# Reordered TensorE steps, LayerNorm by tile and a VectorE-only end in an attention and feed-forward layer

## The chip, the cores and the metric

The kernel runs on the 8 cores of one Trainium2 chip, two of the 16 batches on each core, with no exchange between cores. The time is the device time in microseconds (us) of the slowest core. A core has five engines with a queue of instructions each: TensorE (PE in the profile, its weight loads PEld), VectorE (DVE), ScalarE (ACT), GpSimd (POOL) and SyncE (SP). Each works its queue in order; between engines only semaphores order anything.

## The reference

For each batch `x` and `ctx` are 256 x 256. With 16 heads of 16 columns, keys and values both `ctx`, and a window of 64 positions to either side:

```
s = (LN(x)_h @ ctx_h.T) / 4, -inf where |i - j| > 64
x1 = x + concat_h(softmax(s) @ ctx_h) @ Wp.T + b
x2 = LN(x1)
out = x1 + (silu(x2 @ Wg.T) * (x2 @ Wu.T)) @ Wd.T
```

The weights of the second half are integers from -127 to 127 divided by 127; the hidden width is 768. All is float32.

## The kernel before

Every order is written out by hand: one list of calls for each engine, and each call begins with the semaphore waits that it needs. A position of a batch lies in one of two tiles of 128 rows, so a core has four tiles: 0 and 1 of batch 0, 2 and 3 of batch 1.

**Attention** goes in 8 groups of 4 heads, groups 0 to 3 for batch 0, 4 to 7 for batch 1. In step k TensorE computes the scores of group k (`scores`, L606, with masks added by matmuls), VectorE takes the negated row maxima of it (`max_inner`, `max_outer`), TensorE turns these (`neg_turn`, L659), VectorE copies them as float16 (`neg_copy`, L445). One step later TensorE computes the transposed scores with the maxima subtracted, two heads at a time (`scoresT`, L679), ScalarE takes the exponential (`exps`), GpSimd clears what is outside the window (`mask`), and three steps later TensorE sums the values, with a column of ones for the denominators (`sum_heads`, L702). ScalarE copies the sums to SBUF (`heads_copy`, L333). All this stands in the loop over k at L804 to L828. Group 7 is masked before the exponential (`masksT`) and not by GpSimd.

**From heads to x1.** When a batch's four groups are copied, `heads_turn(i)` (L722) transposes tile i's four 128 x 128 pieces on TensorE; `divide(i)` (L452) on VectorE takes the reciprocals of the denominators and multiplies; `y_turn(i)` (L735) transposes the result in two pieces, a copy brings it to SBUF (`yT_copy`: VectorE for tiles 0 and 1 together, ScalarE for 2 and 3), `project(i)` (L742) multiplies with Wp, and `residual1(i)` (L459) on VectorE adds x and takes the statistics for the second LayerNorm. Tiles 0 and 1 go through this inside steps 6 and 7, tiles 2 and 3 after the last `sum_heads`.

**Second LayerNorm**, by batch: `spread2(b)` (L466) on VectorE makes the variances of both tiles, `root2(b)` (L280) on GpSimd the power -1/2, `norm2(b)` (L473) on VectorE normalises both tiles, `x2_turn(b)` (L755) transposes them, ScalarE rounds to float16 (`x2_high`), VectorE takes what the rounding left (`x2_low`). Matmuls run on both parts.

**Feed-forward** goes in 13 units: 6 blocks of 128 hidden columns for each batch, the last block of batch 1 in two halves of 128 positions (units 11 and 12). For each unit TensorE does gate and up (`gate_up`, L762), ScalarE the silu (`silu`), VectorE the product (`hidden`, L483, into `hf`), ScalarE the rounded part (`hidden_high`, into `hh`), GpSimd (batch 0) or VectorE (batch 1, `hidden_low`, L492) the rest (`hl`), and three units later TensorE multiplies both with Wd (`down`, L782). `residual2(i)` (L501) on VectorE makes the output tile, which SyncE stores.

**PSUM banks** are dealt out by hand (L187 to L206): tile 2's and 3's transposed heads, transposed y, projection and down result lie in banks SUMS and STS[2].

TensorE's order at the place of the change, steps 6 and 7 and after (L812 to L848), in its own words:

```
if k == G - 1: y_turn(0); y_turn(1)
sum_heads(k - 3); scoresT(k - 1, 0)
if k == G - 2: heads_turn(0)
neg_turn(k); scoresT(k - 1, 1)
if k == G - 2: heads_turn(1)
```

behind which come `sum_heads(5)`, the last `masksT`, `scoresT(7, 0)` and `(7, 1)` with `project(0)` and `project(1)` between, `sum_heads(6)`, `sum_heads(7)`, `heads_turn(2)`, `heads_turn(3)`, `x2_turn(0)`, `y_turn(2)`, `y_turn(3)`, `project(2)`, `gate_up(0)`.

## Time and profile before

| what | us |
|---|---|
| three runs | 75.43, 74.34, 74.58; median 74.58 |
| the profiled execution | 75.14 |
| span of its slowest core (first to last instruction) | 73.6 |
| spans of the eight cores | 72.1 to 73.6 |
| TensorE busy in that span | 60.9 (83%), 944 matmuls |
| VectorE busy | 45.8 (62%) |
| ScalarE busy | 38.2 (52%) |
| GpSimd busy | 33.3 (45%) |

The profiled execution took 1.5 us more than its span, for what lies before the first and behind the last instruction. A busy TensorE isn't TensorE at its peak, since matmuls overlap and their ends are modelled; its idle pieces are what the timeline shows in brackets behind an instruction, with what ended them. L12 is line 12 of the kernel before; a line can be that of a helper, as `psum L693` for the first four matmuls of every `scoresT`.

### The profile page before, as it was taken

How to read it: one execution, taken by the hardware profiler on the slowest of the kernel's cores; microseconds unless marked ns; L12 is line 12 of the kernel's file. 1: busy time of each engine (PE TensorE's matmuls, PEld its weight loads, DVE VectorE, ACT ScalarE, POOL GpSimd, SP SyncE). 2: the span in 40 equal slices, each digit the busy share in tenths (PEclk: the TensorE clock that was granted, in tenths of full speed). 3: DMA queues.
4: the chain of work that ended last, by engine and by line, in shares of the span. 5: the costliest groups of instructions: out<-in, count | busy, mean ns of one | idle time of the engine just before them, and what ended most of it. 6: DMA issues, size and time to landing. Idle time of an engine off the chain costs nothing.

```text
span 73.6 us, 2663 instructions; the slowest of 8 cores (72.1 to 73.6 us)
## 1 busy us (share of the span) xinstructions
PE 60.9 (83%) x944; PEld 44.5 (60%) x944; DVE 45.8 (62%) x109; ACT 38.2 (52%) x89; POOL 33.3 (45%) x68
## 2 busy tenths in 40 slices
PE   0899079959779999998798899678998999999830
PEld 0898067636455757465464566365886878889500
DVE  0717989988964767575593405667483962668760
ACT  3503999564446564645505654577127284465600
POOL 4800054596989597969293840120007273300000
PEclk9999999999999999999999999999999999999999
DMA  0395000046043524444342500000000000002203
GB/s 0 75 340 156 0 0 9 0 93 124 9 58 58 77 35 50 70 39 77 31 76 25 91 0 0 0 0 0 9 0 0 0 0 0 4 9 71 76 20 122
DMA packets 2317, 3.32 MB, mean 45 GB/s; under 512 B 256, under 2 KB 1664, under 8 KB 2304
## 3 DMA queue, kind: packets, MB, share of 16 engines
q0 software_dynamic: 864, 1.18, 11.6%
q1 hardware_dynamic: 1440, 1.97, 9.4%
q8 instruction: 8, 0.13, 0.7%
q14 instruction: 5, 0.04, 0.3%
HBM read 3.80 MB, written 0.52 MB: 59 GB/s over the span
## 4 chain that ended last, share of the span: by engine, by line
PE 63%; DVE 10%; issue 9%; DMA 6%; ACT 5%; POOL 1%; DVEq 1%; ACTq 0%; POOLq 0%
PE psum L778 14%; PE psum L717 7%; PE psum L791 6%; DMA X<-x 6%; PE psum L752 5%; PE psum L601 5%; PE psum L693 4%; PE psum L641 3%; PE psum L635 3%; PE psum L622 3%; PE psum L697 3%; PE psum L668 2%; PE psum L732 2%; PE psum L738 1%; ACT probs L331 1%
## 5 line engine op out<-in xcount | busy, mean ns | idle before, releaser
L331 ACT ACTIVATE probs<-psum 128x384 f32<-128x384 f32 x32 | 14.0, 488 | 6.9 <-PE psum L697 6.8
L274 POOL TENSOR_SCALAR_AFFINE_SELECT probs<-probs 128x256 f32<-128x256 f32 (+2 forms) x32 | 14.2, 477 | 5.7 <-ACT probs L331 5.7
L442 DVE TENSOR_REDUCE neg<-psum 128x4 f32<-128x768 f32 x8 | 7.7, 956 | 2.6 <-PE psum L642 2.3
L297 POOL TENSOR_TENSOR hl<-hf,hh 128x256 f16<-128x256 f32 x6 | 4.0, 669 | 10.4 <-DVE var L471 7.4
L351 ACT ACTIVATE gs<-psum 128x256 f32<-128x256 f32 (+1 forms) x13 | 4.8, 366 | 7.2 <-PE psum L778 6.9
L489 DVE SCALAR_TENSOR_TENSOR hf<-psum,gs 128x256 f32<-128x256 f32 (+1 forms) x13 | 5.1, 402 | 4.2 <-ACT gs L351 4.1
L335 ACT ACTIVATE heads<-psum 128x256 f32<-128x256 f32 x8 | 3.1, 383 | 8.5 <-PE psum L717 8.5
L798 PE MATMUL psum<-ident 128*128 128x128 f32 x32 | 5.6, 345 | 2.2 <-POOL ident L231 2.2
L717 PE MATMUL psum<-probs,vals 128*32 128x192 f32 x128 | 6.7, 330 | 0.8 <-issue 0.4
L693 PE MATMUL psum<-negT,pick 64*128 64x192 f16 x64 | 6.0, 247 | 0.8 <-ACT probs L331 0.6
L798 PEld LDWEIGHTS psum<-ident 128*128 128x128 f32 x32 | 5.2, 255 | 2.2 <-issue 2.1
L791 PE MATMUL psum<-wdT,hh 128*128 128x256 f16 x24 | 5.9, 272 | 0.7 <-issue 0.3
L356 ACT ACTIVATE hh<-hf 128x256 f16<-128x256 f32 (+1 forms) x13 | 5.1, 394 | 1.9 <-DVE hf L489 1.9
L778 PE MATMUL psum<-xl,wgT 128*128 128x256 f16 (+1 forms) x26 | 6.1, 264 | 0.0
L778 PE MATMUL psum<-xh,wgT 128*128 128x256 f16 (+1 forms) x26 | 6.1, 264 | 0.0
L778 PE MATMUL psum<-xl,wuT 128*128 128x256 f16 (+1 forms) x26 | 6.1, 265 | 0.0
L778 PE MATMUL psum<-xh,wuT 128*128 128x256 f16 (+1 forms) x26 | 6.1, 264 | 0.0
L791 PE MATMUL psum<-wdT,hl 128*128 128x256 f16 x24 | 5.9, 272 | 0.0
L431 DVE COPY stack<-psum 128x1024 f16<-128x1024 f16 x6 | 4.1, 688 | 2.7 <-PE psum L601 2.7
L697 PE MATMUL psum<-stack 64*128 64x192 f16 x64 | 5.5, 242 | 0.0
L438 DVE TENSOR_REDUCE neg<-psum 128x4 f32<-128x512 f32 x8 | 5.4, 680 | 0.0
L407 DVE TENSOR_SCALAR xn<-X,mv,rstd 128x256 f32<-128x256 f32 x8 | 3.8, 501 | 2.4 <-POOL rstd L283 2.2
(96 smaller groups left out, 150.1 us busy)
## 6 DMA issues: line engine op xcount, KB each, us to landing
X<-x SPq DMA_DIRECT2D x2, 256.0 KB, 4.6
ctxs<-ctx SPq DMA_DIRECT2D x2, 256.0 KB, 4.8
out<-yo SPq DMA_DIRECT2D x4, 128.0 KB, 1.9
wgT<-wg POOLq DMA_DIRECT2D x2, 192.0 KB, 3.4
wuT<-wu POOLq DMA_DIRECT2D x2, 192.0 KB, 3.4
wdT<-wd POOLq DMA_DIRECT2D x2, 192.0 KB, 3.5
wpT<-wp SPq DMA_DIRECT2D x1, 256.0 KB, 3.4
bias_all<-bias SPq DMA_DIRECT2D x1, 128.0 KB, 4.1
```

The lines of the kernel that those rows point to most:

```text
L274: nc.gpsimd.affine_select(out=p, in_=p, compare_op=ALU.is_ge, fill=0.0, base=base, pattern=[[0, size], [step, n]], channel_multiplier=cm). ...
L331: nc.scalar.activation(probs[:, n], bank_st(n)[:, 0:2 * BAND], ACT.Exp, scale=DH ** -0.5).then_inc(s_P, 1)
L356: nc.scalar.activation(hh[:, b, j, lo:hi], hf[:, n % GU_BUF, lo:hi], ACT.Copy).then_inc(s_hh, 1)
L438: nc.vector.tensor_reduce(max_into(g, 0), bank_outer.rearrange("p (c j k) -> p c j k", c=2, j=2), AX_X, ALU.max, negate=True).then_inc(s_m ...
L442: nc.vector.tensor_reduce(max_into(g, 1), psum[:, INNER:INNER + 2, 0:2 * BAND].rearrange("p c (j k) -> p c j k", j=2), AX_X, ALU.max, nega ...
L489: nc.vector.scalar_tensor_tensor(out=hf[:, n % GU_BUF, lo:hi], in0=bank_gu(n)[:, T + lo:T + hi], scalar=WSCALE * HSCALE, in1=gs[:, n % GU_ ...
L693: mm(bank_st(n + c)[:, q * BAND:(q + 1) * BAND], pick[rows(c), j], negT[rows(c), g % 2, q * WINDOW:q * WINDOW + BAND], start=q == 0 and no ...
L697: last = mm(bank_st(n + c)[:, q * BAND:(q + 1) * BAND], k_of(g, c, j)[:, q * P:(q + 1) * P], q_of(g, c, j)[:, q * WINDOW:q * WINDOW + BAND ...
L717: last = mm(psum[VW * r:VW * (r + 1), bank_sums(g), q * WINDOW:q * WINDOW + BAND], vals[:, b * QT + q, h0 + r, :], probs[:, GROUP * g + r, ...
L778: last = mm(bank_gu(n)[:, half * T + lo:half * T + hi], w[:, u, j * P:(j + 1) * P], part[:, b, u, lo:hi], start=u == 0 and v == 0, stop=u ...
L791: last = mm(bank_down(b * QT + q), part[:, b, j, q * P:(q + 1) * P], wdT[:, j, :], start=j == 0 and v == 0 and (b == 1 or q == 0), stop=j ...
L798: mm(psum[:, SUMS, 0:P], ident[:], ident[:], start=True, stop=True)
```

## The change

TensorE: in step 2 `scoresT(1, 1)` is issued ahead of `neg_turn(2)`. In step 6 `neg_turn(6)` and `scoresT(5, 1)` come first and `heads_turn(0)` last; `heads_turn(1)` moves into step 7, behind `scores(7)`; `y_turn(0)` and `y_turn(1)` move behind step 7, with one `masksT` behind them and ahead of `sum_heads(5)`. Batch 1's heads are transposed group by group for both tiles (`heads_turn1`): groups 4 and 5 behind one wait, 6 and 7 behind a wait each. `x2_turn` goes by tile, with `y_turn(2)` and `y_turn(3)` behind the first and the second. The banks of tiles 2 and 3 are exchanged to suit.

VectorE: `divide(0)` moves behind `neg_copy(6)`, `divide(1)` into step 7 ahead of `neg_copy(7)`. LN2 of batch 0 goes by tile: `spread2` and `norm2` of tile 0 and 1 apart, the divisions of tiles 2 and 3 between. ScalarE copies `yT(2)` ahead of `x2_high(0)`. GpSimd takes two powers for batch 0. For units 11 and 12 VectorE computes `hh` and `hf` from PSUM and then `hl`; ScalarE does no `hidden_high` for them, `hidden_low(10)` comes ahead of unit 11's products, and `down` of these units waits for `hh` first and for `hl` ahead of its second matmul.

```diff
         def bank_heads(i):
-            return psum[:, (TURN, TURN, SUMS, STS[2])[i], :]
+            return psum[:, (TURN, TURN, STS[2], STS[1])[i], :]
...
-                def root2(b):
-                    t = slice(b * QT, (b + 1) * QT)
-                    pool.wait_ge(s_va2, b + 1)
-                    nc.gpsimd.tensor_tensor(rstd2[:, t], var2[:, t], neghalf[:], ALU.pow).then_inc(s_rs2, 1)
+                def root2(t, n):
+                    pool.wait_ge(s_va2, n)
+                    nc.gpsimd.tensor_tensor(rstd2[:, t], var2[:, t], neghalf[:, 0:t.stop - t.start], ALU.pow).then_inc(s_rs2, 1)
...
-                root2(0)
+                root2(slice(0, 1), 1)
+                root2(slice(1, 2), 2)
...
+                yT_copy(2)
                 x2_high(0)
-                yT_copy(2)
                 yT_copy(3)
                 for n in range(NU):
                     silu(n)
-                    if 1 <= n < NU - 1:
+                    if 1 <= n <= NU - QT:
                         hidden_high(n - 1)
...
-                for n in range(NU - 2, NU):
-                    hidden_high(n)
...
+                def hidden_halves(n):
+                    b, j, lo, hi = UNITS[n]
+                    dve.wait_ge(s_gs, n + 1)
+                    dve.wait_ge(s_hl[b], n - GU_BUF - b * HT + 1)
+                    for dst, done in ((hh[:, b, j, lo:hi], s_hh), (hf[:, n % GU_BUF, lo:hi], s_h)):
+                        nc.vector.scalar_tensor_tensor(out=dst, in0=bank_gu(n)[:, T + lo:T + hi], scalar=WSCALE * HSCALE,
+                                                       in1=gs[:, n % GU_BUF, lo:hi], op0=ALU.mult, op1=ALU.mult).then_inc(done, 1)
+                    dve.wait_ge(s_h, n + 1)
+                    hidden_low(n)
...
+                    if g == G - 1:
+                        divide(1)
+                    neg_copy(g)
                     if g == G - 2:
                         divide(0)
-                    neg_copy(g)
-                    if g == G - 2:
-                        divide(1)
                 yT_copy()
                 residual1(0)
+                spread2(slice(0, 1))
                 residual1(1)
-                spread2(0)
+                spread2(slice(1, 2))
                 norm2(0)
                 divide(2)
+                norm2(1)
                 divide(3)
                 x2_low(0)
                 residual1(2)
                 for n in range(NU):
-                    hidden(n)
+                    if n < NU - QT:
+                        hidden(n)
                     if HT < n < NU - 1:
                         hidden_low(n - 1)
+                    if n >= NU - QT:
+                        hidden_halves(n)
...
+                def heads_turn1():
+                    pe.wait_ge(s_P, B * HEADS)
+                    for gi in range(NG):
+                        if gi != 1:
+                            pe.wait_ge(s_ho, NG + max(gi, 1) + 1)
+                        for i in range(QT, NT):
+                            last = head_turn(i, gi)
+                            if gi == NG - 1:
+                                last.then_inc(s_hT, 1)
...
                 def down(n):
                     b, j, lo, hi = UNITS[n]
-                    pe.wait_ge(s_hl[b], n - b * HT + 1)
+                    if n < NU - QT:
+                        pe.wait_ge(s_hl[b], n - b * HT + 1)
+                    else:
+                        pe.wait_ge(s_hh, n + 1)
...
                     for q in range(lo // P, hi // P):
                         for v, part in enumerate((hh, hl)):
+                            if n >= NU - QT and v == 1:
+                                pe.wait_ge(s_hl[b], n - b * HT + 1)
...
                     if k == G - 1:
-                        y_turn(0)
-                        y_turn(1)
+                        heads_turn(1)
                     if k >= 3:
                         sum_heads(k - 3)
                     scoresT(k - 1, 0)
                     if 1 < k and k + 2 < G:
                         turn_parts(k + 2)
-                    if k == 1:
-                        scoresT(0, 1)
+                    if k in (1, 2):
+                        scoresT(k - 1, 1)
+                    neg_turn(k)
+                    if k > 2:
+                        scoresT(k - 1, 1)
                     if k == G - 2:
                         heads_turn(0)
-                    neg_turn(k)
-                    if k > 1:
-                        scoresT(k - 1, 1)
-                    if k == G - 2:
-                        heads_turn(1)
+                y_turn(0)
+                y_turn(1)
+                masksT(LAST)
                 sum_heads(G - 3)
-                masksT(LAST)
...
-                heads_turn(2)
-                heads_turn(3)
-                x2_turn(0)
+                heads_turn1()
+                x2_turn(0, 0)
                 y_turn(2)
+                x2_turn(0, 1)
                 y_turn(3)
                 project(2)
```

## Rows read from the trace of the kernel before

**Rows 1.** Chain that ended last: shares of the span by engine.

```profile
PE 63%; DVE 10%; issue 9%; DMA 6%; ACT 5%; POOL 1%; DVEq 1%; ACTq 0%; POOLq 0%
```

**Rows 2.** Busy us by stage: window, length, PE, PEld, DVE, ACT, POOL (instructions), clock, DMA.

```profile
21.70:33.60 11.90, 11.64 (x280) 7.42 (x280) 8.09 (x14) 6.39 (x15) 10.00 (x20) 1.00 0.44 64
...
33.60:42.30 8.70, 7.40 (x110) 4.68 (x106) 4.78 (x11) 4.42 (x11) 5.86 (x15) 1.00 0.36 53
...
45.60:51.90 6.30, 4.86 (x53) 3.39 (x53) 3.86 (x13) 3.62 (x9) 0.72 (x1) 1.00 0.00 0
...
51.90:67.00 15.10, 14.80 (x129) 12.52 (x128) 9.25 (x26) 7.18 (x22) 4.60 (x7) 1.00 0.01 4
```

**Rows 3.** Timeline, step 2: start, us, engine, line, [idle before <-what ended it].

```profile
19.57 0.27 PE L668 MATMUL psum<-ident,neg 128*66 128x128 f32 x1 [0.41 <-DVE neg L438]
...
19.89 0.34 PE L693 MATMUL psum<-negT,pick 64*128 64x192 f16 x4
...
20.32 0.30 PE L622 MATMUL psum<-masks,ident_b 64*64 64x256 bf16 x4
```

**Rows 4.** Timeline, steps 6 and 7.

```profile
33.85 0.38 ACT L335 ACTIVATE heads<-psum 128x256 f32<-128x256 f32 x1 [0.96 <-PE psum L717]
...
34.45 0.42 PEld L732 LDWEIGHTS psum<-ident,heads 128*128 128x128 f32 x4 [0.51 <-issue]
...
34.48 0.63 PE L732 MATMUL psum<-ident,heads 128*128 128x128 f32 x4 [0.31 <-ACT heads L335]
...
35.21 0.26 DVE L454 RECIPROCAL inv<-psum 128x16 f32<-128x16 f32 x1 [1.01 <-PE psum L732]
...
35.57 0.42 DVE L456 TENSOR_TENSOR y<-psum,inv 128x256 f32<-128x256 f32 x1
...
36.15 0.63 PE L732 MATMUL psum<-ident,heads 128*128 128x128 f32 x4 [0.38 <-DVE y L456]
...
39.88 0.27 PE L668 MATMUL psum<-ident,neg 128*66 128x128 f32 x1 [0.21 <-ACT heads L335]
...
41.16 0.86 PE L717 MATMUL psum<-probs,vals 128*32 128x192 f32 x16 [0.27 <-POOL probs L274]
```

**Rows 5.** Timeline, from the last heads to the last projections.

```profile
47.27 0.38 ACT L335 ACTIVATE heads<-psum 128x256 f32<-128x256 f32 x1 [0.27 <-PE psum L717]
...
47.55 0.72 POOL L283 TENSOR_TENSOR rstd<-var,neghalf 128x2 f32<-128x2 f32 x1 [4.32 <-DVE var L471]
...
47.95 1.06 PE L732 MATMUL psum<-ident,heads 128*128 128x128 f32 x8 [0.81 <-ACT heads L335]
...
50.08 0.43 DVE L456 TENSOR_TENSOR y<-psum,inv 128x256 f32<-128x256 f32 x1
...
50.46 0.38 ACT L339 ACTIVATE yT<-psum 128x256 f32<-128x256 f32 x1
...
50.65 0.41 PE L738 MATMUL psum<-ident,y 128*128 128x128 f32 x2 [0.28 <-DVE y L456]
...
50.99 1.10 PE L752 MATMUL psum<-wpT,yT 128*128 128x256 f32 x4
```

**Rows 6.** Timeline, the last two half units.

```profile
68.56 0.42 DVE L495 TENSOR_TENSOR hl<-hf,hh 128x256 f16<-128x256 f32 x1
...
69.18 0.29 DVE L489 SCALAR_TENSOR_TENSOR hf<-psum,gs 128x128 f32<-128x128 f32 x1 [0.20 <-ACT gs L351]
...
69.97 0.29 DVE L495 TENSOR_TENSOR hl<-hf,hh 128x128 f16<-128x128 f32 x1 [0.30 <-ACT hh L356]
...
70.41 0.27 PE L791 MATMUL psum<-wdT,hh 128*128 128x256 f16 x1 [0.22 <-DVE hl L495]
...
70.52 0.27 PE L791 MATMUL psum<-wdT,hl 128*128 128x256 f16 x1
```

**Rows 7.** Timeline, VectorE: two products in one row, nothing awaited between.

```profile
57.98 0.74 DVE L489 SCALAR_TENSOR_TENSOR hf<-psum,gs 128x256 f32<-128x256 f32 x2
```

**Rows 8.** The page's DMA queues: packets, MB, share of 16 engines.

```profile
q8 instruction: 8, 0.13, 0.7%
```

More of the change, by code:

```diff
@@ L464, in residual1, with spread2, norm2 @@
                     nc.vector.bn_stats(st2[:, i, :], X[:, i, :]).then_inc(s_st2, 1)
-                def spread2(b):
-                    t = slice(b * QT, (b + 1) * QT)
-                    for i in range(b * QT, (b + 1) * QT):
+                def spread2(t):
+                    for i in range(t.start, t.stop):
                         variance(i, st2, mv2, s_st2, s_mv2)
-                    dve.wait_ge(s_mv2, (b + 1) * QT)
+                    dve.wait_ge(s_mv2, t.stop)
                     nc.vector.tensor_scalar(var2[:, t], mv2[:, t, 1], EPS, None, ALU.add).then_inc(s_va2, 1)
-                def norm2(b):
-                    dve.wait_ge(s_rs2, b + 1)
-                    for i in range(b * QT, (b + 1) * QT):
-                        norm(i, mv2, rstd2, xn2, s_xn2)
+                def norm2(i):
+                    dve.wait_ge(s_rs2, min(i, QT) + 1)
+                    norm(i, mv2, rstd2, xn2, s_xn2)
                 def x2_low(b):
@@ L566, in _ @@
                         residual2(n - HT - 2)
-                for n in range(NU - 2, NU):
-                    hidden_low(n)
                 residual2(2)
@@ L574, in _ @@
                 mm = nc.tensor.matmul
-                def turn(dst, src, b, u):
-                    for q in range(QT):
-                        last = nc.tensor.transpose(dst[:, q * P:(q + 1) * P], src[:, b * QT + q, u * P:(u + 1) * P], ident[:])
-                    return last
                 def turn_parts(g):
@@ L720, in sum_heads, with head_turn @@
                     last.then_inc(s_av, 1)
+                def head_turn(i, gi):
+                    b, q = divmod(i, QT)
+                    return nc.tensor.transpose(bank_heads(i)[:, gi * P:(gi + 1) * P], heads[:, b * NG + gi, q * P:(q + 1) * P], ident[:])
                 def heads_turn(i):
[L723 to L724 removed]
+                    pe.wait_ge(s_ho, NG)
                     if i == 0:
                         pe.wait_ge(s_stack, G - 2)
[L727 removed]
+                    else:
                         pe.wait_ge(s_y, 1)
[L729 to L730 removed]
                     for gi in range(NG):
[L732 removed]
+                        last = head_turn(i, gi)
                     last.then_inc(s_hT, 1)
+                def heads_turn1():
[4 more added lines that the diff above has]
+                        for i in range(QT, NT):
+                            last = head_turn(i, gi)
+                            if gi == NG - 1:
+                                last.then_inc(s_hT, 1)
                 def y_turn(i):
@@ L753, in project, with x2_turn @@
                     last.then_inc(s_pr, 1)
-                def x2_turn(b):
-                    pe.wait_ge(s_xn2, (b + 1) * QT)
-                    if b == 0:
+                def x2_turn(b, q):
+                    pe.wait_ge(s_xn2, b * QT + q + 1)
+                    if b == 0 and q == 0:
                         pe.wait_ge(s_yc0, 1)
                     for u in range(DT):
-                        turn(bank_x2(b, u), xn2, b, u).then_inc(s_x2T, 1)
+                        last = nc.tensor.transpose(bank_x2(b, u)[:, q * P:(q + 1) * P], xn2[:, b * QT + q, u * P:(u + 1) * P], ident[:])
+                        if q == QT - 1:
+                            last.then_inc(s_x2T, 1)
                 def gate_up(n):
@@ L852, in _ @@
                     if n == HT - 2:
-                        x2_turn(1)
+                        x2_turn(1, 0)
+                        x2_turn(1, 1)
                     down(n - 3)
```

20 lines of the change are left out of this document (8 added, 12 removed).

## The prediction, made before the changed kernel ran

> **What bounds the kernel now.** I read the page first, then the busy time by stage, then the timeline around each place that the change touches. All times are positions in the span of the profiled execution, in us, on its slowest core; TensorE's granted clock is 1.00 in every stage, the upper of its two levels [rows 2]. The page has the chain that ended last on TensorE for 63% of the span [rows 1]: this is a kernel of TensorE's order, and time is won only where TensorE stands idle on that chain. The stages tell where that is [rows 2]: in steps 3 to 5 (21.7 to 33.6) it is busy 11.64 of 11.90 us and in the feed-forward stretch (51.9 to 67.0) 14.80 of 15.10, and there is nothing to win; in steps 6 and 7 and their end (33.6 to 42.3) it is idle 8.70 - 7.40 = 1.30 us; between the last scores and the feed-forward part (45.6 to 51.9) 6.30 - 4.86 = 1.44 us. A third idle piece is in step 2, 0.41 us ahead of the turn of the maxima [rows 3]. The fourth place is the end, where ScalarE, VectorE and TensorE take turns on the last half unit [rows 6].
>
> **Step 2 (scoresT(1, 1) ahead of neg_turn(2)): -0.40 us.** neg_turn(2) starts at 19.57 after 0.41 us of idle time, which VectorE's outer maxima end [rows 3]. The eight matmuls of scoresT(1, 1) do not need these maxima. They run from 19.89 to the next step's masks at 20.32, so 0.43 us [rows 3]. Moved ahead, they fill 19.16 to 19.59, neg_turn(2) starts 0.02 later than now, and scores(3) starts straight behind it: 0.41 - 0.02, taken as 0.40. TensorE is busy nearly throughout from there to step 6 [rows 2], so I carry all of it. Bounds: 0.41 (the whole idle piece) and 0 (if neg_copy(2), which stays where it is on VectorE, holds TensorE further on by as much). I take nearly the upper end: the copy's first reader, scoresT(2, 0), stands behind all of scores(3) and a heads' sum.
>
> **Steps 6 and 7 (bank-0 transposes and the copies around them): -0.70 us.** The matmuls are the same; I count idle pieces. Now: 0.31 before heads_turn(0), which waits for ScalarE's copy of group 3 (ending 33.85 + 0.38 = 34.23); 0.38 before heads_turn(1), which waits for VectorE's divide(0); 0.21 before neg_turn(7), behind the copy of group 4; 0.27 before the heads' sum of group 5 at 41.16 [rows 4]. The profile names GpSimd's mask there, but the masks that this sum awaits were done with the step before; what its wait list has beside them is neg_copy(7), which follows neg_turn(7). That makes 1.17 of the stage's 1.30 [rows 2]; the 0.13 left I put before the two y_turns, behind divide(1).
> After, in the same order. neg_turn(6) is now first behind scoresT(5, 0); it needs the same copy of group 3, and maxima that end as late, so the 0.31 stays. scoresT(5, 1) follows without a wait, so that heads_turn(0) starts about 35.23 instead of 34.48, and its result reaches VectorE 0.73 later (34.48 to 35.21 [rows 4]), at 35.96. divide(0) takes 35.57 + 0.42 - 35.21 = 0.78, so it ends at 36.74, and TensorE sees that 0.15 later (35.99 to 36.15). Scores(7) stands between and keeps TensorE busy from about 35.78 to 36.77. So heads_turn(1) waits 0.12 instead of 0.38. The two y_turns are moved behind scoresT(6, 1), near 40, where divide(1) is long done: their 0.13 goes. In their new place they stand between neg_turn(7) and the sum of group 5, and give neg_copy(7) the time that TensorE now spends idle: the 0.27 goes. (divide(1) now stands ahead of neg_copy(7) on VectorE, 0.78, and starts when the maxima of step 7 end, near 38.3; so both are over before the sum, near 40.6.) The 0.21 before neg_turn(7) stays, since the copy of group 4 still follows its sum. Left: 0.31 + 0.12 + 0.21 = 0.64 of 1.30, so about 0.66 is won; adding up the starts of the moved pieces gave me 0.78, and I take 0.70. What is queued behind the new wait of heads_turn(1) is the sum of group 4, then ScalarE's copy of it and neg_turn(7): each 0.1 us more there is 0.1 us more at the end. Bounds: 0.35 (heads_turn(1) waits as long as now) and 0.97 (all of 1.30 but the 0.31 that the copy sets, and 0.02).
>
> **Batch 1's heads by group, LN2 by tile: -0.58 us.** Now eight transposes start at 47.95, 0.15 to 0.30 after the copy of the last group (47.27 + 0.38 = 47.65) and after 0.81 us of idle time [rows 5]. Six of the eight need only earlier groups and move into that gap; two are left behind the last copy. Those start at 47.80. A transpose takes 0.42 / 4 = 0.11, so from the start of the last of four (34.48 + 3 x 0.11 = 34.81) to the reciprocal (35.21) it is 0.40 [rows 4], and divide(2) can start at 48.20. On VectorE the first tile's norm is by then done: its statistics come from project(0), which stands a masked scoresT ahead of project(1), and GpSimd's power for it is over before the second one starts, where the only one starts now, at 47.55 [rows 5]. From 48.20 VectorE's queue is divide(2), norm2(1), divide(3). divide(2) ends at 48.98. An instruction that needs nothing from the one ahead starts before that one has ended: two full-width products, 0.42 each like their neighbours [rows 4, 6], take 0.74 together, so 0.32 from start to start [rows 7]. So norm2(1) starts at 48.90, the reciprocal of tile 3 at 49.22, its product at 49.58, and it ends at 50.00, against 50.08 + 0.43 = 50.51 now [rows 5]: 0.51 earlier. One wait more goes: project(2) starts at 50.99 because ScalarE's copy of yT(2) ends at 50.46 + 0.38 = 50.84 [rows 5]. That copy now stands ahead of the x2 copies, and y_turn(2) starts 0.14 after divide(2), at 49.12, so the copy is over at about 50.0. y_turn(3) starts 0.14 behind its product, now (50.65) as then (50.14 to 50.15), and project(2) follows its two transposes by some 0.25 (an estimate: 2 x 0.11 and a start): 50.41 against 50.99, hence 0.58. gate_up(0) needs the low halves of x2; by the same steps these end about 51.15, and gate_up(0) comes about 51.35, so they are hidden, by 0.2 us only. The extra small instructions (one power on GpSimd, one addition on VectorE) fall between project(0) and project(1), where VectorE waits for TensorE. Two powers instead of one cost nothing as long as the second, 47.55 to 48.27, is done before 48.90. Bounds: 0.81 (all the idle time before the eight transposes) and 0.15 (if the low halves come half a us late).
>
> **The last two half units on VectorE: +0.33 us.** ScalarE's rounding (hh) of units 11 and 12 goes, with two hand-overs; VectorE gets two products more, from PSUM, and does hh, hf and hl itself. In the old order the product of unit 11 ran ahead of hl(10). Now hl(10), which starts at 68.56 because it needs ScalarE's hh(10), stands first in the queue [rows 6]. An instruction starts about 0.10 before the end of the one ahead where it awaits nothing [rows 7], so half-width ones of 0.29 [rows 6] every 0.20; where one awaits a semaphore of its own engine it is 0.10 from end to start (35.21 + 0.26 to 35.57 [rows 4]), and I take 0.17 for hl, which awaits two. The starts are then: hh(11) 68.89, hf(11) 69.09, hl(11) 69.55, hh(12) 69.75, hf(12) 69.95, hl(12) 70.41, ending 70.70. Now hl(12) starts at 69.97 and ends at 70.26 [rows 6]. That is 0.44 later. TensorE gives 0.11 back, the distance of the last two matmuls [rows 6], since the one with hh has run by then. So 0.33 is lost. The unit of cover is gone here: nothing else runs at the end, so all of it counts. Bounds: 0.24 gained (if hl(10) weren't in the way, hh and hf of unit 12 would start at 69.18, as the product does now [rows 6], and hl(12) would end at 70.13) and 0.65 lost (no overlap at all on VectorE).
> A rule of the Trainium skill speaks against this step: VectorE: DVE Perf Modes, section The DRAIN you can't avoid, has a VectorE instruction start only when the pipe of the one ahead is empty, though it lets one that isn't held start earlier. By it the four overlaps of about 0.1 in this list would go and the tail would lose some 0.73. The rows say otherwise: 0.32 from start to start where one lasts 0.42 [rows 7].
>
> **The sum.** 0.40 + 0.70 + 0.58 - 0.33 = 1.35 us. The profiled execution took 75.14 (span 73.6 and 1.5 around it) and would take 73.8; it lies 0.56 above the median of the runs shown, 74.58, so the median would come to 73.2. 2% of 74.58 is 1.49 us, which is about what a measurement of this kernel can tell from no change: the forecast is just inside that.
>
> **The rivals.**
> *The tail costs nothing.* If VectorE takes hh(11) while it would have waited for hh(10), or the half products are cheaper to write as f16, the tail gains up to 0.24 instead: 1.92 us in all, 72.7. For it: one hand-over each way less. Against it: hl(10) at 68.56 is ahead in program order. Chance 0.13.
> *The idle time of steps 6 and 7 only moves.* heads_turn(0) comes 0.75 later than now, and with it divide(0); if neg_copy(6), which is put ahead of divide(0), delays it by another 0.4, heads_turn(1) waits as now and so does all behind it: 0.15 won instead of 0.70, so 73.8. For it: VectorE gives TensorE work and TensorE gives it back four times in two steps. Against it: scores(7) gives a us of cover. Chance 0.16.
> *LN2's hand-overs take the gain of the heads.* x2_turn(0, 1) stands between y_turn(2) and y_turn(3), and the low halves have only 0.2 us of cover. If gate_up(0) waits for them 0.45, 0.13 is left of 0.58: 73.7. Chance 0.11.
> *VectorE doesn't overlap.* Then the tail loses 0.73, and 0.95 us is left: 73.6. Chance 0.03, as rows 7 stand against it.
> *Slower: TensorE outruns its instructions.* Its program comes in 8 loads of 0.13 MB together, which took 0.7% of 16 engines' 73.6 us, so about 8.2 us or 1.03 each [rows 8]. They share the DMA engines with the weights in steps 3 to 7. If TensorE, less idle, waits in full for three of them, 3.1 - 1.35 = 1.7 us are lost: 76.3; it is slower than before from the second on (75.3). For it: its pace is the only thing that the loads depend on, and the change quickens it. Against it: the count of instructions hardly changes, and in steps 3 to 5, where they run beside the weights, TensorE's idle time is 0.26 us in all [rows 2]. Chance 0.04.
>
> **How the numbers follow.** The forecast has 0.53; alone it spans 72.8 to 73.6. The range of 72.5 to 74.0 takes in the first four rivals and leaves out the slower one and the sum of unlucky ends. Faster by over 2% (73.09 and below): two fifths of the forecast's own share, 0.22, and the cheap tail, 0.13, with a little of the rest, 0.37. Slower by over 2%: 0.03. The rest, 0.60, is within.
>
> **What would show it.** Right: no idle time before scoresT(1, 1) and neg_turn(2) in step 2; at most 0.2 before heads_turn(1), none before the y_turns and the sum of group 5; two transposes, not eight, behind the last copy of heads, and project(2) directly behind y_turn(3); at the end a VectorE that runs without a gap from hl(10) to hl(12), and about 0.3 more from the end of the last gate_up to the last product. Wrong: a longer wait of heads_turn(1) than 0.4, a wait of gate_up(0) for xl, or a tail that is shorter than now.

## The result, and the profile of the changed kernel

The changed kernel takes 74.22 us (median of 20 runs), the kernel before 75.06 in the same series: a ratio of 0.9923, 95% interval 0.9895 to 0.995, about 0.58 us. The ratio compares the fast runs of each kernel alone, those at most 1.5% above its fastest with no die slowed by a lower clock, so it isn't the quotient of the two medians (0.989). That is a gain of under 2%, less than half of the 1.35 us forecast; the time lies 1.0 us above the forecast and 0.2 us above its range.

Two cores end late, and the slowest sets the time. The spans of three of the lines for single cores and dies:

```profile
core 2: 71.3 us, clock 1.000
...
core 4: 73.0 us, clock 1.000
core 5: 73.0 us, clock 0.998
```

The median of the eight spans fell from 72.55 to 71.63 us, the slowest only from 73.6 to 73.0. Most of the latter is chance: it is core 4 in both executions, and its first turn of the maxima, which lies ahead of the change, came at 13.42 before and at 12.86 now. The table says where: for each core the time from the first weight load of one part to that of the next, here the median of eight (the last line ends at the last output's residual on VectorE).

| Stretch | before | after | change | forecast |
|---|---|---|---|---|
| first turn of the maxima to first heads' sum | 8.26 | 7.95 on 4 cores, 8.23 to 8.78 on 4 | -0.31 to +0.52 | -0.40 |
| fourth to sixth heads' sum | 8.28 | 7.91 | -0.37 | |
| sixth heads' sum to project(1) | 3.46 | 3.26 | -0.20 | -0.70 with the line above |
| project(1) to gate_up(0) | 7.14 | 6.48 | -0.66 | -0.58 |
| gate_up(6) to gate_up(12) | 7.47 | 7.77 | **+0.30** | 0 |
| gate_up(12) to the last residual | 3.03 | 3.37 | +0.34 | +0.33 |

The other stretches differ by 0.1 at most. Only the start, up to the first turn of the maxima, is 0.26 earlier in the median; it lies ahead of the change, and from core to core it differs by 1.57 us in the trace before and by 0.94 in this one. Cores 4 and 5 are last for two reasons: their first turn comes 0.64 and 0.69 us behind the median, and the first line of the table takes 8.78 and 8.51 us there. So three parts did about what was forecast, one stall was added on every core, and one on half of them. (Some expectations below count the last two stretches from other instructions: 7.54 and 7.85, 2.93 and 3.26. The differences are the same.)

The page's chain by engine, and its instruction queues, against [rows 1, 8]:

```profile
q8 instruction: 8, 0.13, 0.7%
q14 instruction: 4, 0.03, 0.2%
...
PE 56%; issue 11%; DVE 9%; ACT 7%; POOL 6%; DMA 5%; DVEq 1%; ACTq 0%; POOLq 0%
```

TensorE's share of the chain fell from 63% to 56%, and "issue", time in which an engine waits for nothing that the profile shows, rose from 9% to 11%. Busy time by stage, in stretches moved to where the same work now lies, against [rows 2]:

```profile
21.70:33.60 11.90, 11.65 (x280) 7.39 (x280) 7.27 (x13) 6.40 (x15) 9.19 (x18) 1.00 0.40 55
33.60:41.50 7.90, 7.20 (x108) 4.46 (x104) 4.84 (x10) 4.25 (x10) 5.91 (x15) 1.00 0.46 66
44.80:50.80 6.00, 5.02 (x56) 3.44 (x55) 4.12 (x14) 3.79 (x9) 1.22 (x2) 1.00 0.01 3
50.80:66.20 15.40, 14.92 (x130) 12.50 (x128) 9.39 (x26) 7.32 (x22) 4.61 (x7) 1.00 0.02 6
```

TensorE's idle time in steps 6 and 7 fell from 1.30 to 0.70 us; the feed-forward stretch, where there was nothing to win, grew from 15.10 to 15.40.

Step 2 on core 4, TensorE's timeline (against [rows 3]):

```profile
18.53 0.50 PE L699 MATMUL psum<-negT,pick 64*128 64x192 f16 x4
18.80 0.39 PE L703 MATMUL psum<-stack 64*128 64x192 f16 x4
19.12 0.30 PE L674 MATMUL psum<-ident,neg 128*66 128x128 f32 x1
...
21.67 0.85 PE L723 MATMUL psum<-probs,vals 128*32 128x192 f32 x15 [1.23 <-POOL probs L274]
```

The 0.41 us ahead of the maxima's turn is gone: nothing stands in brackets at 19.12 (a gap under 0.15 us gets no bracket). Instead there are 1.23 us ahead of the first heads' sum, 0.41 in the kernel before. The row names GpSimd's mask; on cores without the stall the same place shows 0.41 and "issue".

Steps 6 and 7 (against [rows 4]):

```profile
34.47 0.27 PE L674 MATMUL psum<-ident,neg 128*66 128x128 f32 x1 [0.35 <-ACT heads L335]
...
35.27 0.66 PE L730 MATMUL psum<-ident,heads 128*128 128x128 f32 x4
...
36.97 0.63 PE L730 MATMUL psum<-ident,heads 128*128 128x128 f32 x4
...
39.04 0.27 PE L674 MATMUL psum<-ident,neg 128*66 128x128 f32 x1 [0.22 <-ACT heads L335]
...
39.97 0.66 PE L756 MATMUL psum<-ident,y 128*128 128x128 f32 x4
...
40.72 0.86 PE L723 MATMUL psum<-probs,vals 128*32 128x192 f32 x16
```

Both heads transposes, the y transposes and the sum of group 5 start without a bracket; only the two waits for ScalarE's copies are left.

From the last heads to the feed-forward part (against [rows 5]):

```profile
46.48 1.13 PE L730 MATMUL psum<-ident,heads 128*128 128x128 f32 x8
...
46.68 0.38 ACT L335 ACTIVATE heads<-psum 128x256 f32<-128x256 f32 x1 [0.27 <-PE psum L723]
...
47.97 0.43 DVE L454 TENSOR_TENSOR y<-psum,inv 128x256 f32<-128x256 f32 x1
48.31 0.41 DVE L405 TENSOR_SCALAR xn<-X,mv,rstd 128x256 f32<-128x256 f32 x1
...
48.99 0.42 DVE L454 TENSOR_TENSOR y<-psum,inv 128x256 f32<-128x256 f32 x1
...
49.56 0.41 PE L756 MATMUL psum<-ident,y 128*128 128x128 f32 x2 [0.28 <-DVE y L454]
...
49.81 1.03 PE L770 MATMUL psum<-wpT,yT 128*128 128x256 f32 x4
...
50.67 0.27 PE L798 MATMUL psum<-xh,wgT 128*128 128x256 f16 x1
```

The transposes start before the last copy (46.68) and not behind it; project(2) is 0.25 behind the last y transposes, and gate_up(0) follows it without a wait.

What was not foreseen, at batch 1's low halves (VectorE and the reader):

```profile
58.61 0.42 DVE L477 TENSOR_TENSOR xl<-psum,xh 128x256 f16<-128x256 f32 x1 [0.15 <-ACT xh L344]
...
59.25 0.42 DVE L477 TENSOR_TENSOR xl<-psum,xh 128x256 f16<-128x256 f32 x1 [0.22 <-issue]
...
59.82 0.27 PE L798 MATMUL psum<-xh,wgT 128*128 128x256 f16 x1 [0.26 <-DVE xl L477]
```

The second low half starts 0.64 us behind the first, on all eight cores; before, it was 0.34. Its wait was met at 58.82; VectorE then stood still for no shown reason, and TensorE waits for it.

The end (VectorE, against [rows 6]):

```profile
67.62 0.43 DVE L502 TENSOR_TENSOR hl<-hf,hh 128x256 f16<-128x256 f32 x1 [0.28 <-ACT hh L356]
...
67.97 0.28 DVE L494 SCALAR_TENSOR_TENSOR hh<-psum,gs 128x128 f16<-128x128 f32 x1
...
68.17 0.28 DVE L494 SCALAR_TENSOR_TENSOR hf<-psum,gs 128x128 f32<-128x128 f32 x1
...
68.62 0.29 DVE L502 TENSOR_TENSOR hl<-hf,hh 128x128 f16<-128x128 f32 x1 [0.17 <-DVE hf L494]
...
68.83 0.28 DVE L494 SCALAR_TENSOR_TENSOR hh<-psum,gs 128x128 f16<-128x128 f32 x1
...
69.49 0.29 DVE L502 TENSOR_TENSOR hl<-hf,hh 128x128 f16<-128x128 f32 x1 [0.17 <-DVE hf L494]
```

VectorE runs from hl(10) to hl(12) with no gap but its own two waits: starts 0.35, 0.20, 0.45, 0.21, 0.20 and 0.46 apart.

### The profile page after: what moved, and what is told of

The parts are those of the page before. It is cut to its first block, busy times and chain, and to the rows that moved or that the text cites. A ratio compares the mean times of both kernels' runs of the same rounds, so it can differ in the third digit from the quotient of the medians.

```text
span 73.0 us, 2673 instructions; the slowest of 8 cores (71.3 to 73.0 us)
## 1 busy us (share of the span) xinstructions
PE 61.2 (84%) x944; PEld 44.8 (61%) x944; DVE 46.6 (64%) x112; ACT 37.7 (52%) x87; POOL 33.9 (46%) x69
## 4 chain that ended last, share of the span: by engine, by line
PE 56%; issue 11%; DVE 9%; ACT 7%; POOL 6%; DMA 5%; DVEq 1%; ACTq 0%; POOLq 0%
PE psum L798 9%; PE psum L723 9%; DMA X<-x 5%; PE psum L607 5%; PE psum L770 5%; PE psum L699 5%; POOL probs L274 4%; PE psum L816 3%; PE psum L730 3%; PE psum L703 3%; PE psum L641 2%; PE psum L647 2%; PE psum L674 2%; PE psum L628 2%; ACT hh L356 2%
## 5 line engine op out<-in xcount | busy, mean ns | idle before, releaser
L485 DVE SCALAR_TENSOR_TENSOR hf<-psum,gs 128x256 f32<-128x256 f32 x11 | 4.6, 421 | 4.1 <-ACT gs L351 4.1
L723 PEld LDWEIGHTS psum<-probs,vals 128*32 128x32 f32 x128 | 3.8, 109 | 2.9 <-issue 2.5
L356 ACT ACTIVATE hh<-hf 128x256 f16<-128x256 f32 x11 | 4.5, 410 | 1.6 <-DVE hf L485 1.6
```

Of the source, the lines that this page charges most:

```text
L356: nc.scalar.activation(hh[:, b, j, lo:hi], hf[:, n % GU_BUF, lo:hi], ACT.Copy).then_inc(s_hh, 1)
L723: last = mm(psum[VW * r:VW * (r + 1), bank_sums(g), q * WINDOW:q * WINDOW + BAND], vals[:, b * QT + q, h0 + r, :], probs[:, GROUP * g + r, ...
```

## The experiments

### VectorE's stall: the place in the program or the work?

In both kernels VectorE's 187th record in the trace (instructions and waits, counted from 0) comes some 0.3 us late on all cores. Before, that is a wait of unit 6's product; the change adds four records ahead of it, and now it is the second low half.

**e1, the changed kernel with five idle waits late.**

```diff
+    if n == HT - 2:
+        for _ in range(5):
+            dve.wait_ge(s_const, 1)
```

> The changed kernel with five more waits on VectorE (on a semaphore that has long had its value) ahead of unit 4's hidden product, where VectorE is idle for 0.9 us; nothing is left out of the computation. In the changed kernel VectorE stands still for some 0.30 us on all eight cores at its second low part of batch 1's LN2 output (xl, 59.25 after a wait that was met at 58.82), and in the kernel before it stood still for as long at the same place counted in instructions of its program, which was a wait with slack there. Theory A (place in the program): the stall stays at that count, falls now on the wait of unit 4's product, which has the slack, and xl's two parts run back to back again (start to start 0.34 to 0.36 us in place of 0.64); gate_up of unit 6 to gate_up of unit 12 takes 7.54 us again in place of 7.85, and the time falls by 0.31 us against the changed kernel, to a ratio of about 0.988 against the kernel before. Theory B (the transposes by tile or the bank make the second part late): 0.64 us and 7.85 us stay, and the ratio stays near 0.992.

Ratio 0.9891 (0.9828 to 0.9954). The two halves are one row again (core 5), 0.34 from start to start, and gate_up(6) to gate_up(12) takes 7.47 on all cores:

```profile
58.04 0.76 DVE L477 TENSOR_TENSOR xl<-psum,xh 128x256 f16<-128x256 f32 x2
```

**e3, the kernel before with four such waits at the same place.**

> The kernel before with four more waits on VectorE (on a semaphore that has long had its value) ahead of unit 4's hidden product. That puts batch 1's second xl at the count of instructions at which it stands in the changed kernel. Theory A (place in the program): VectorE now stalls there by 0.30 us, xl start to start goes from 0.34 to 0.64 us, gate_up of unit 6 to gate_up of unit 12 takes 7.85 in place of 7.54 us, and the kernel before becomes 0.3 us slower, a ratio of about 1.004. Theory B (the change's own transposes by tile or banks make the second xl late): nothing moves, 0.34 and 7.54 us, ratio 1.000.

Ratio 1.0049 (1.0014 to 1.0084), 7.78 us on all cores, and the stall stands in a kernel that has nothing of the change (core 4):

```profile
59.07 0.42 DVE L481 TENSOR_TENSOR xl<-psum,xh 128x256 f16<-128x256 f32 x1 [0.15 <-ACT xh L344]
59.71 0.42 DVE L481 TENSOR_TENSOR xl<-psum,xh 128x256 f16<-128x256 f32 x1 [0.21 <-issue]
```

Theory A holds both ways (the measured 1.0049 has the expected 1.004 in its interval): the place in the program makes the stall, not the transposes by tile or the banks.

**e13, the five waits early**, ahead of neg_copy(0):

> The changed kernel with the same five waits on VectorE, but already ahead of the copy of the first turned maxima, near 12 us, where VectorE's queue waits 0.6 us for TensorE. In every trace so far VectorE's 59th and 187th recorded instruction (counted from 0) come some 0.3 us later than those around them lets expect: the 59th is the inner maxima of step 1, 0.47 us behind its wait in place of 0.07. Theory A (every 128th instruction pays about 0.3 us, whatever it is): both stalls move by five, the 59th is now the copy's own wait and the 187th that of unit 4's product, both with slack; the inner maxima of step 1 start 0.07 us behind their wait, the second xl 0.34 behind the first, unit 6 to unit 12 takes 7.47 us, and the time falls by 0.30 us (xl) plus up to 0.3 us (step 1) against the changed kernel, ratio 0.984 to 0.988. Theory B (only the place at xl is of this kind, and the inner maxima start late for a reason of their own, such as the type or the bank): 0.47 us stays there, and the ratio is that of the five late waits, 0.988 to 0.990.

Ratio 0.991 (0.9871 to 0.9948). The low halves are 0.34 apart, and the 59th record, 128 ahead of the 187th, has moved too: the inner maxima of step 1 have lost their stall (e14 below shows the row). It is worth 0.04 us and not 0.3: from the first turn of the maxima to the first heads' sum it is 7.91 to 7.92 us on five cores in place of 7.95, and 8.19 on the three that TensorE's stall hits (below). Theory A is right about the count and was wrong about the price.

### The tail

**e2, the old tail in the changed kernel** (the last hunks of the diff undone on ScalarE, VectorE and TensorE):

> The changed kernel with the last two half units done as in the kernel before (product once on VectorE, high part on ScalarE, low part on VectorE). Theory A (the two products in a row on VectorE cost 0.33 us, as the prediction worked out): from gate_up of the last unit to the last output's residual takes 2.93 us again in place of 3.26, and the time falls by 0.33 us against the changed kernel, to a ratio of about 0.988. Rival (the tail costs nothing, since TensorE's last projections end it): 3.26 stays within 0.1 and so does the ratio of 0.992. The stall at batch 1's second xl stays at 0.30 us by the theory of the place in the program, since nothing ahead of it moves.

From gate_up(12) to the last residual 3.03 us on all cores in place of 3.37; ratio 0.9836 (0.9746 to 0.9925), better than the 0.988 that 0.34 us make, which its wide interval takes in. Theory A: the tail costs 0.34.

**e4, only the last half unit on VectorE.**

```diff
-    if n >= NU - QT:
+    if n == NU - 1:
         hidden_halves(n)
...
-    if 1 <= n <= NU - QT:
+    if 1 <= n:
         hidden_high(n - 1)
```

with a semaphore of its own for the last high part, and hl(11) between hf(12) and hl(12).

> The changed kernel in which only the last half unit makes its high part on VectorE; the half unit ahead of it makes it on ScalarE again, behind the last Silu. Theory A (what costs time at the end is that VectorE does the two halves one behind the other): the last unit's high product starts right behind its Silu, VectorE has one instruction less and the last hop through ScalarE is gone too; from gate_up of the last unit to the last residual takes some 2.7 us, 0.5 to 0.6 less than the changed kernel's 3.26 and 0.2 to 0.3 less than the 2.93 of the kernel before, ratio 0.984 to 0.986. Rival (the matmuls of the last down projections or the residuals set the end): not under 2.93, ratio 0.988 or above.

The same stretch takes 2.87 us on all cores: 0.50 less than the changed kernel and 0.16 less than the old tail. VectorE on core 4:

```profile
67.32 0.29 DVE L495 SCALAR_TENSOR_TENSOR hh<-psum,gs 128x128 f16<-128x128 f32 x1 [0.20 <-ACT gs L352]
67.52 0.28 DVE L495 SCALAR_TENSOR_TENSOR hf<-psum,gs 128x128 f32<-128x128 f32 x1
67.72 0.55 DVE L507 TENSOR_TENSOR hl<-hf,hh 128x128 f16<-128x128 f32 x2
```

The high part now starts behind its Silu, not behind unit 11. The idea of the change was good; doing it for both halves spoiled it. The ratio, 0.9883 (0.9841 to 0.9926), is above the expected one, which lies at the lower end of the interval. In the profiled execution core 0, the slowest, stalled 1.1 us ahead of the first heads' sum; that this made the ratio is not shown.

### The parts alone, in the kernel before

**e5, step 2's order** (`k in (1, 2)`):

> The kernel before with the new order in step 2 alone (both halves of group 1's transposed scores ahead of the turn of group 2's maxima). The prediction gave it 0.40 us. In the changed kernel, from the first turn of the maxima to the first heads' sum takes 7.95 us on the cores without a stall and 8.23 to 8.78 on four of eight, against 8.26 on seven of eight before. Theory A (the order brings 0.30 us, and part of it is lost on some cores because TensorE gets to a part of its program that the instruction queue has not loaded yet; the wait there ends 1.2 to 1.6 us after that 16 KB load's end): 7.95 us where the load ends more than some 1.5 us ahead of that point, 0.27, 0.55 or 0.82 us more where it ends later, and a ratio of 0.996 to 1.000 since the slowest core sets the time. Rival (these stalls come from the change's other parts): 7.95 us on all eight cores, ratio 0.994 to 0.996.

First turn to first heads' sum: 7.96 us on four cores, 8.51 to 8.80 on the others; ratio 1.0012 (0.9965 to 1.0059), a little above the expected 0.996 to 1.000. Theory A: this edit alone brings 0.30 on an undisturbed core, and no gain in time can be seen, though the interval reaches down to 0.26 us of it.

**e6, the orders of steps 6 and 7:**

> The kernel before with the new orders of steps 6 and 7 alone (the first heads' transposes and their divides, the y transposes and the heads' sum of group 5). The prediction gave them 0.70 us. Theory A (they alone make what the changed kernel shows there): fourth to sixth heads' sum 7.91 us in place of 8.28, sixth heads' sum to the second projection 3.26 in place of 3.45, 0.56 us in all, ratio about 0.9925. Rival (the other banks of the heads' transposes are needed for part of it): 0.2 to 0.4 us, ratio 0.995 to 0.997. The second projection to unit 0's gate_up stays at 7.14 us by A; by the rival that the idle only moves it grows by what was won.

Fourth to sixth heads' sum 7.91 us, sixth to project(1) 3.26, on all cores; project(1) to gate_up(0) 7.13: 0.57 us, and none of it is given back. Theory A. The ratio, 0.9847 (0.9765 to 0.9929), is better than these 0.57 us make (0.9925, inside the interval); from so few runs it can't tell more.

**e7, batch 1's heads by group and LN2 by tile:**

> The kernel before with batch 1's heads transposed group by group and LN2 of batch 0 by tile alone, with their banks. The prediction gave them 0.58 us. Theory A: second projection to gate_up of unit 0 takes 6.48 us in place of 7.14, a gain of 0.66, of which VectorE's stall at batch 1's second xl (these parts bring all the instructions that shift it there) takes 0.30 back between unit 6 and unit 12: 7.77 in place of 7.47; net 0.36 us, ratio about 0.995. Rival (the stall at xl comes from step 2 or steps 6 and 7): 7.47 stays and the ratio is 0.991.

project(1) to gate_up(0) 6.48 us, gate_up(6) to gate_up(12) 7.78, on all cores; ratio 0.9917 (0.9877 to 0.9958), with the expected 0.995 inside. Theory A: these parts win 0.66 and bring the waits that move VectorE's stall.

### TensorE's stall ahead of the first heads' sum

TensorE's instructions come in 16 KB loads. On core 4 of the changed kernel the one ahead of that place began at 19.01. These are the DMA queues from 17.4 to 19.0 and from 19.0 to 20.0 (packets, MB, share of 16 engines); q1 carries the projection's weights and the bias:

```profile
q1 hardware_dynamic: 25, 0.02, 36.8%
...
q8 instruction: 1, 0.02, 5.8%
q1 hardware_dynamic: 7, 0.00, 1.1%
```

The load starts only with the last of those packets. It ended at 19.93, and TensorE went on at 21.24. Over the 56 cores of seven traces with the new step 2 and the transfers at their place (the changed kernel, e1, e2, e4, e5, e10, e13), 25 stall here, in steps of about 0.27 us, up to 1.64, on average 0.25; each stall ends 1.22 to 1.56 us behind the load's end. With the old order (the kernel before, e3, e6, e7) it is 10 of 32 and 0.09. The load took 0.9 us at least and up to 2.8.

The 0.41 us on the cores called unstalled may be a first step of the same kind. TensorE's weight loads stand still for 0.25 us there, and for 0.52, 0.80, 1.07 on the stalled ones; on eight of the 120 cores of all traces but e8 it is 0.01, and the stretch is 0.26 us shorter (7.65 to 7.70 us, in the old order 7.99). That step is not explained here, and "no stall" below means no more than it.

**e8, the transfers right behind the inputs** (`sp.wait_ge(ld_c[1], 16)` in place of `sp.wait_ge(s_nc, 1)`):

> The changed kernel in which SyncE issues the loads of the projection's weights and of the bias when batch 1's context has landed (at about 7 us) and not when the first maxima are copied (13 to 14 us); nothing else moves. In all traces so far TensorE's 16 KB instruction load that ends ahead of the first heads' sum starts 4.3 to 6.2 us after the first turn of the maxima and takes 0.9 to 2.8 us, while these 384 KB are under way. Theory A (these loads delay it, and it makes the stalls at the first heads' sum): it now starts 4.3 us after that turn and takes about 0.95 us on all cores, and the first turn to the first heads' sum takes 7.95 us on all eight; the slowest core is no longer set by that stall, and the time falls by 0.2 to 0.5 us against the changed kernel, ratio 0.985 to 0.989. Theory B (the stalls come from something else, such as GpSimd's masks of the probabilities or the semaphores there): 8.2 to 8.8 us on several cores as before, ratio 0.992. If the early loads hold up the start (context and inputs of other cores), the first turn of the maxima comes later than 12.0 to 12.9 us.

Slower: ratio 1.013 (1.0071 to 1.0189). No core stalls at the first heads' sum, but all do at the boundary ahead of it, whose load now shares the engines (10.74 to 13.01 on core 6, in place of about 1 us). The chain of core 6, whose clock stayed at 1.00:

```profile
13.20 0.20 PE psum L641
13.40 0.77 issue
14.17 0.24 PE psum L642
```

My time for theory A was wrong, since I had looked at one load only; its mechanism is shown once more: the stall goes where the transfers go, and it ends 1.2 us behind the load (14.17).

**e9, the transfers between the two loads** (`sp.wait_ge(s_mB, 1)`):

> The changed kernel in which SyncE issues the projection's weights and the bias when the first inner maxima are done, some 1.8 us earlier than in the changed kernel and 4 us later than in the run with the early loads; nothing else moves. In the changed kernel TensorE's first 16 KB load of the span is over some 1.2 us ahead of the first turn of the maxima, the next begins 4.3 us behind that turn where nothing holds it, and these 384 KB now lie 2.0 to 6.2 us behind it; in this run they should lie 0.3 to 4.3 behind it, so between the two loads. Theory A (a load that these transfers delay makes the stall at the first heads' sum, and delayed the one before it in the run with the early loads): the load starts 4.3 to 4.5 us behind the turn and takes about 0.95 us on most cores, the first turn to the first heads' sum takes 7.95 us on at least seven of eight, no other place stalls, and the time falls by 0.2 to 0.5 us against the changed kernel: ratio 0.986 to 0.990. Rival (any earlier transfer costs as much as the early ones did): a stall of 0.5 us or more stays at this or the boundary before, ratio 0.992 or above.

First turn to first heads' sum takes 7.96 or 7.97 us on all eight cores, no stall. Core 4 from 17.0 to 18.6, where the load is alone:

```profile
DMA packets 1, 0.02 MB, mean 10 GB/s; under 512 B 0, under 2 KB 0, under 8 KB 0
...
q8 instruction: 1, 0.02, 4.5%
```

Ratio 0.9883 (0.9835 to 0.9931): in the expected range, though its interval overlaps that of the changed kernel.

**e12, the projection's weights only behind the first heads' sum:**

> The changed kernel in which the bias is loaded where it was and the projection's weights (256 of the 384 KB) only after the first heads' sum, beside the gate weights and TensorE's next 16 KB load. Theory A: the load ahead of the first heads' sum is shortened to about 1 us on most cores and the first turn to the first heads' sum takes 7.95 us on at least six of eight; but the next load, at 21.7 to 23 us, now has these transfers beside it, so that a stall of 0.3 to 1 us can come at the boundary behind it: first to fourth heads' sum 11.2 to 12.0 in place of 10.9 to 11.4 us. The time lies between that of the changed kernel and 0.4 us less, ratio 0.988 to 0.993. Rival (it is the bias, read once for every partition, that holds the load, not the weights): 8.2 us and more on as many cores as before.

7.96 or 7.97 us on all cores, so the bias alone doesn't hold the load long enough to stall TensorE; ratio 0.9937 (0.9885 to 0.999), no gain on the changed kernel. Seven cores show 10.9 to 11.4 us from first to fourth heads' sum, as before. On core 5 it was 14.55: a later load began only at 30.21, some 3 us later than on the others, and TensorE stood until 1.36 us behind its end. Whether the moved weights did that is open: they had landed 5 us before (24.49), and with the weights at their place TensorE stands at the same boundary on core 2 of e2 and core 7 of e10 (12.26 and 11.99 us from first to fourth sum).

### Together

**e10, e1 and e4 in one kernel.**

> The changed kernel with the mixed tail and with five waits ahead of unit 4's hidden product; the loads where they were. By the sum of the parts measured so far: 0.31 (second xl) and 0.50 (tail) less than the changed kernel on each core: unit 6 to unit 12 7.47 us, last unit to last residual 2.87, the stalls at the first heads' sum unchanged (two to six cores of eight at 8.2 to 9.1 us). Ratio 0.981 to 0.984.

Ratio 0.9845 (0.9783 to 0.9906); gate_up(6) to gate_up(12) 7.47 us and the end 2.87 on all cores; three cores stalled ahead of the first heads' sum, one by 1.64.

**e11, with e9 too.**

> The same with the loads of the projection's weights and the bias between TensorE's two instruction loads as well. Theory A: 7.47, 2.87 and 7.95 us on nearly all cores, 0.2 to 0.5 us less than the same kernel without the move: ratio 0.976 to 0.981. Rival (the stalls do not set the slowest core, its start does): the same ratio within 0.002 as without the move.

Ratio 0.9792 (0.9724 to 0.986), 73.51 us against 75.09: faster than both kernels, with no core stalled at the first heads' sum. That it is faster than e10, by the move alone, is not shown: the two intervals overlap.

**e14, e11 with the waits of e13 in place of those of e1.**

> The same early waits in place of the late ones in the kernel with the mixed tail and with the loads between the two instruction loads of TensorE. Theory A: from the first turn of the maxima to the first heads' sum 7.65 to 7.8 us in place of 7.96 on nearly all cores, all else as in the run without them; ratio 0.974 to 0.979. Theory B: 7.96 us, ratio 0.978 to 0.980.

73.37 us against 75.03, ratio 0.9836 (0.9779 to 0.9893): the same as e11 within the intervals, and above both expectations, into which its interval reaches. The inner maxima of step 1, in the changed kernel and then here:

```profile
14.41 0.96 DVE L440 TENSOR_REDUCE neg<-psum 128x4 f32<-128x768 f32 x1 [0.29 <-issue]
```

```profile
14.32 0.40 DVE L406 TENSOR_SCALAR xn<-X,mv,rstd 128x256 f32<-128x256 f32 x1
14.64 0.94 DVE L441 TENSOR_REDUCE neg<-psum 128x4 f32<-128x768 f32 x1
```

The 0.29 us of "issue" are gone, but TensorE gets only 0.04 of them on five cores (7.91 or 7.92 us). The other three show 7.65, which I had expected on nearly all; these are cores without TensorE's 0.25 us ahead of the sum, and e11, without the early waits, has two such cores at 7.70. So on either kind of core VectorE's 0.29 us are worth 0.04 or 0.05: theory A is wrong.

## Why the prediction was right or wrong

**What bounds the kernel, and where the idle time lies: right.** All that was won lies in three of the four places named; at the fourth, the end, a loss was forecast and came. What failed is the premise that nothing outside these places would move: VectorE's stall in the feed-forward stretch and TensorE's ahead of the first heads' sum took part of the gain back.

**Step 2: the place right, 0.31 for 0.40, and what comes next missed.** The eight matmuls take 0.59 us in their new place (18.53 to 19.12), not 0.43: one of their waits was met only at 18.60, when ScalarE's exponential ended. I had seen only that they don't need the maxima. The step that failed is "I carry all of it": with TensorE earlier, the load of its next instructions is late on about half of the cores, and the slowest core loses the 0.31 again, or more (e5).

**The slower rival had the mechanism.** "TensorE outruns its instructions" got 0.04, with three full loads as its price. The runs show one load, the one beside the projection's weights, 0.27 to 1.64 us of it. I argued against it with steps 3 to 5, where TensorE is hardly idle, and did not look at the load next to the edit. The Trainium skill, Runtime: NRT & Kernel Launch, section Instruction fetch mechanics, has instructions refilled in blocks of 16 KiB (256 instructions) and calls the cost of crossing a block's boundary "mostly hidden". The rows agree on the block (8 loads, 0.13 MB) and less on the hiding: 25 of 56 cores stall here, and none of 32 with the projection's weights elsewhere (e9, e11, e12, e14).

**Steps 6 and 7: 0.57 for 0.70.** The forecast left 0.31 + 0.12 + 0.21 idle; measured are 0.35 + 0.13 + 0.22. The mechanism is right piece by piece. I had two counts, 0.66 and 0.78, and took a value between; the lower was the better. The rival "only moves" is out (e6).

**Heads by group and LN2 by tile: 0.66 for 0.58.** Starts on VectorE, 0.34, 0.32 and 0.36 apart, were forecast as just these; project(2) follows y_turn(3) by 0.25 as estimated. The rival by which gate_up(0) waits for xl is out for batch 0. That the extra small instructions cost nothing was wrong in a way I had no term for: not their time, but their number.

**The term that was missing: +0.30.** VectorE's stall at a fixed count of its program, hidden before, falls on the second low half of batch 1 (e1, e3, e7).

**The tail: 0.34 for 0.33**, with the starts on VectorE as forecast to 0.02. The rivals, that it costs nothing and that VectorE does not overlap, are out: 0.20 from start to start where an instruction takes 0.28. (The prediction prices no overlap twice, 0.65 as a bound and 0.73 as a rival; its own starts, with four overlaps of 0.10, give 0.73.)

The sum, with the measured sizes: -0.31 - 0.57 - 0.66 + 0.30 + 0.34 = -0.90 us on a core without the stall. TensorE's stall takes 0.16 back on the average core (0.25 against 0.09); 0.58 was measured. That the stall takes the rest, by hitting the slowest core, is argued and not shown. With the stall gone (e9) the ratio of 0.9883 makes 0.88 us, which is the sum, but its interval is 0.52 to 1.24 us.

## What to carry to other kernels

Adding or removing instructions on an engine moves every later one against the boundaries at which it stalls: look in the trace for a start that is late with "issue" as its reason at the same count on all cores, and move it under a wait with slack by a few idle waits. Where the time is that of the slowest of several cores, look at all of them before carrying a gain of 0.3 us, since a stall that hits some of them can take it away. Put a transfer that nobody waits for between the instruction loads, not beside one: moved by 1.8 us it cost nothing, moved by 6 us it cost more than the whole change won.

## What the runs showed of the hardware that was not expected

VectorE's 59th and 187th record, 128 apart, come some 0.3 us late in every run, whatever they are, unless a wait hides it. The row of q14 has four loads with 0.03 MB, so 8 KB each; it doesn't say whose they are. On all 88 cores of the eleven traces without five idle waits on VectorE (all but e1, e10, e11, e13 and e14), such a load begins 0.63 to 0.95 us behind the 187th record, so this one seems to be VectorE's. By the block that the Trainium skill states (Runtime: NRT & Kernel Launch, section Instruction fetch mechanics), 8 KB are 128 instructions, an estimate which agrees with the distance of the two records. But the stall isn't a wait for a load under way: on core 4 of the changed kernel the record comes at 59.25, the last load had ended at 31.42 on q14 and at 49.14 on q8, and the next, on q14, began only at 59.93. The stall's length is also the same on all cores and kernels, unlike TensorE's. What it is stays open. TensorE's stall ends 1.2 to 1.6 us behind the end of its load, and it comes in steps of about 0.27 us.
